# A spiking two-layer block on one core: the first late weight row is turned ahead of tile 0's partial stores

## The chip, the cores and the metric

The kernel runs on one core of one Trainium2 chip. The metric is the device time of one execution in microseconds (us); the kernel before takes 1648.01 us, the median of 3 runs (1647.53 to 1648.13).

## The reference

The input x has T=4 time steps, B=32 samples, C=384 channels and N=196 columns. Cut to what matters:

```python
x0 = x                                   # (4, 32, 384, 196)
h = group_norm(x)                        # per sample, 16 groups
h = batchnorm(h, fc2_gamma, fc2_beta)
h = lif(h)                               # spikes 0/1, state over the 4 time steps
h = einsum('tbcn,hc->tbhn', h, fc1_w) + fc1_b     # first product, H = 1536
h = batchnorm(h, fc1_gamma, fc1_beta)    # over all samples and steps
h = lif(h)
out = einsum('tbhn,ch->tbcn', h, fc2_w) + fc2_b   # second product
return x0 + out
# lif: v += (x - v) / 1.5; s = (v >= 1); v *= 1 - s
```

The names in the reference are swapped: `fc2_gamma` belongs to the first normalisation.

## The kernel before, in words

The samples are cut into 16 tiles of two samples (`G = 16`); one tile has 4 x 392 = 1568 columns per channel (`TN`), 392 (`PN`) per time step. Hidden channels are cut into 12 chunks m of 128. First all of x is read for statistics (until about 107 us of the span). Then the first product runs tile by tile: VectorE makes the spikes of a tile, TensorE (PE) multiplies them with the weight, each chunk as a high and a low half in f16 (`w1_hi`, `w1_lo`), ScalarE copies the product from PSUM into one of four stage buffers, VectorE takes its statistics there, and SP stores it to HBM (`h_spill`). When all is stored and the second normalisation is known, the second phase reads it back, makes the second layer's spikes and does the second product. Each engine's order is written out by hand; engines meet at semaphores.

**The first weight.** Its chunks 0 to 5 are prepared by TensorE transposes. Chunks 6 to 11 are the six "late rows" (`LATE_ROWS`). For late row i ScalarE makes the high half (`round_row`, L636, counted by `w1_high_set`), VectorE the low half (`low_row`, L976, counted by `w1_low_set`), and SP turns them with a transposing DMA (`turn_rows`, L371) in three groups: row 0; rows 1 and 2; rows 3 to 5 (`TURNED`). PE waits for the first group before chunk 6 of tile 0, for the second before chunk 7 and for the third before chunk 9.

**Tile 0's first four chunks** are made in pieces, one per time step and chunk (`FIRST = 4`): PE's L1276, ScalarE's `keep_pieces(t)` (L620, four copies per step, counted by `first_read`), VectorE's statistics on L932 (`count_hidden`). Chunk j goes to stage buffer j, and SP stores it in two parts: `store_pieces(j, 0, T - 1)` for steps 0 to 2 (588 KB), once the third step's copy of chunk j is done, and `store_pieces(j, T - 1, T)` for the last step (196 KB), both on L381 and both counted by `h_stored[j]`.

From chunk 4 on a chunk is copied whole by `keep_hidden` (L581). For chunk 4 that copy overwrites stage buffer 0, so it waits for the product, for chunk 0's statistics and for both parts of chunk 0's store:

```python
act.wait_ge(g1_done, j + 1 - FIRST)
if j >= STAGES:
    act.wait_ge(h_counted, j - STAGES + 1)
    act.wait_ge(h_stored[j % STAGES], 16 * (j // STAGES + 1))
```

PE has two PSUM halves for these products: chunk 4 needs all four copies of step 2 (`first_read` of 12), chunk 5 those of the last step (16), and chunk 6 can begin only when `keep_hidden` of chunk 4 has emptied its half:

```python
if j < FIRST + 2:
    pe.wait_ge(first_read, PIECES - T * (FIRST + 1 - j))
else:
    pe.wait_ge(g1_read, j - 1 - FIRST)
```

The low row's work on VectorE stands in tile 0's loop over chunks, ahead of `count_hidden` of chunk 0 (rows 0 to 2) and of chunk 3 (rows 3 to 5).

Of the kernel before, what the change touches and what calls it, by code (L numbers as in the profile page):

```python
# [14 lines left out]
T, B, C, H, N = 4, 32, 384, 1536, 196  # L15
# [21 lines left out]
LATE_ROWS = HC - EARLY_ROWS  # L37
SPLIT_FIRST = LATE_ROWS // 2
# [30 lines left out]
def pair_of(s):  # L69

    return (s + G - XRING) % G
# [30 lines left out]
def spiking_mlp(nc, x, fc1_w, fc1_b, fc1_gamma, fc1_beta, fc2_w, fc2_b, fc2_gamma, fc2_beta, out):  # L102
    with ExitStack() as ctx:
# [232 lines left out]
        def _(sp):  # L336
# [29 lines left out]
            def turn_rows(i):  # L366
                a, b = TURNED[i]
                at = slice((EARLY_ROWS + a) * 2 * KC, (EARLY_ROWS + b) * 2 * KC)
                sp.wait_ge(w1_high_set, b)
                sp.wait_ge(w1_low_set, b)  # L370
                sp.dma_start_transpose(w1_blocks[:, at, :], w1_split[:, a:b, :].rearrange("p m c -> p (m c)")  # L371
                                       ).then_inc(w1_rows_turned[i], 16)
# [6 lines left out]
            def store_pieces(j, t0, t1):  # L379
                sp.wait_ge(first_read, (t1 - 1) * FIRST + j + 1)  # L380
                sp.dma_start(h_spill[0, j, :, t0 * PN:t1 * PN], stage[:, j, t0 * PN:t1 * PN]).then_inc(h_stored[j], 16)  # L381
# [34 lines left out]
            def store_result(n, t):  # L416
                if t == T - 1:
                    for there, here in zip(last_step_dram(out, n), last_step(resid, n)):
# [3 lines left out]
                             resid[:, n % RESIDS, t * PAIR:(t + 1) * PAIR, :, :].rearrange("p b k n -> p b (k n)")  # L422
                             ).then_inc(stored[n % RESIDS], 16)

            for j in range(FIRST):
                if j == 2:
                    turn_rows(0)
                store_pieces(j, 0, T - 1)
            for j in range(FIRST):
                store_pieces(j, T - 1, T)  # L430
# [18 lines left out]
            for i in range(END_JOBS):  # L449
                s, m = JOBS[LAST * HC + i]  # L450
# [53 lines left out]
        def _(act):  # L504
# [3 lines left out]
            def sum_magnitudes(n, i, first=0, last=None):  # L508

                here, _, rows = w_part(n, i)  # L510
                act.wait_ge(w_loaded[n][i], 16)
                for j, row in list(enumerate(range(rows.start, rows.stop)))[first:last]:
                    if n or row:
                        act.wait_ge(w_summed, n * HC + row)
                    act.activation(magnitudes[n], here[:, j, :], ACT.Abs,
                                   accum_out=tiny[:, n, row:row + 1]).then_inc(w_summed, 1)
# [46 lines left out]
            def normalise(s, e):  # L563
                t, k = e // KC, e % KC
                r, g = s % XRING, pair_of(s)
                act.wait_ge(affine1_ready, 1 if s == 0 else 2 if s < XRING else 3)
                act.wait_ge(x_loaded[r][t], 16 * (G // XRING + s // XRING))
                act.activation(x_ring[:, r, t, :, k, :], x_ring[:, r, t, :, k, :], ACT.Identity,  # L568
                               scale=affine1[:, g, e:e + 1], bias=affine1[:, g, T * KC + e:T * KC + e + 1]
                               ).then_inc(y_act, 1)  # L570
# [45 lines left out]
            def keep_pieces(t):  # L616
                for m in range(FIRST):
                    i = t * FIRST + m
                    act.wait_ge(first_done, i + 1)
                    act.activation(stage[:, m, t * PN:(t + 1) * PN], halves[:, i // T % 2, i % T, :], ACT.Copy  # L620
                                   ).then_inc(first_read, 1)
# [11 lines left out]
            def round_row(i):  # L633
                m = EARLY_ROWS + i
                act.wait_ge(w_scales, 2)
                act.activation(w1_high[:, i, :].rearrange("p (k q) -> p k q", k=KC), w1_by_chunk[:, m, :, :], ACT.Copy,  # L636
                               scale=scale1[:, 0, m:m + 1]).then_inc(w1_high_set, 1)

            for e in range(T * KC // 2):
                normalise(1, e)  # L640
            keep_pieces(2)
            for i in range(SPLIT_FIRST):
                round_row(i)
            keep_pieces(3)
            for e in range(T * KC // 2, T * KC - KC):
# [29 lines left out]
            for i in range(END_JOBS):  # L675
                s, m = JOBS[LAST * HC + i]
# [52 lines left out]
        def _(dve):  # L729
            count = [0]  # L730

            def link(ins):
                count[0] += 1
                ins.then_inc(dve_step, 1)
                dve.wait_ge(dve_step, count[0])
# [10 lines left out]
            def weight_scales(n, sc, first, last):  # L746
                dve.wait_ge(w_summed, n * HC + last)
                big = tiny[:, n, first:last]
                link(dve.tensor_scalar(big, big, 2.0 ** -100, None, ALU.max))
                expo = tiny[:, 2 + n, first:last].bitcast(I32)  # L750
                link(dve.tensor_scalar(expo, big.bitcast(I32), 0x7F800000, None, ALU.bitwise_and))
                link(dve.tensor_scalar(sc[:, 0, first:last].bitcast(I32), expo, -1.0, float(268 << 23), ALU.mult, ALU.add))
                link(dve.tensor_scalar(sc[:, 1, first:last].bitcast(I32), expo, float(-(14 << 23)), None, ALU.add))
                dve.sem_inc(w_scales, 1)
# [169 lines left out]
            def count_hidden(j):  # L924
                s, m = JOBS[j]
                if j >= FIRST:
                    dve.wait_ge(g1_read, j + 1 - FIRST)
                if s == 0:
                    for t in range(T):
                        if j < FIRST:  # L930
                            dve.wait_ge(first_read, t * FIRST + j + 1)
                        ins = dve.bn_stats(h_stats[:, m, t, :], stage[:, j % STAGES, t * PN:(t + 1) * PN])  # L932
                else:
                    for i in range(BLOCKS):
                        ins = dve.bn_stats(h_stats[:, m, T + (s - 1) * BLOCKS + i, :],  # L935
                                           stage[:, j % STAGES, i * BANK:(i + 1) * BANK])
                ins.then_inc(h_counted, 1)
# [35 lines left out]
            def low_row(i):  # L973
                m = EARLY_ROWS + i
                dve.wait_ge(w1_high_set, i + 1)
                dve.scalar_tensor_tensor(out=w1_low[:, i, :].rearrange("p (k q) -> p k q", k=KC), in0=w1_by_chunk[:, m, :, :],  # L976
                                         scalar=scale1[:, 0, m:m + 1],
                                         in1=w1_high[:, i, :].rearrange("p (k q) -> p k q", k=KC),
                                         op0=ALU.mult, op1=ALU.subtract).then_inc(w1_low_set, 1)

            def gather_early(m):

                late = h_triplets[:, m, 2 * EARLY_SETS - 1, :]
                link(dve.bn_aggr(h_moments[:, m, :], h_triplets[:, m, 0:2 * EARLY_SETS, :].rearrange("p s v -> p (s v)")))
                dve.memset(late[:, 0:1], float(EARLY_COLUMNS)).then_inc(early_part, 1)
                dve.tensor_copy(late[:, 1:2], h_moments[:, m, 0:1]).then_inc(early_part, 1)
                dve.tensor_scalar(late[:, 2:3], h_moments[:, m, 1:2], float(EARLY_COLUMNS), None, ALU.mult
                                  ).then_inc(early_part, 1)

            for s in range(LAST - 1):  # L990
                if s == EARLY - 1:
                    dve.wait_ge(par1_loaded, 48)
                    link(dve.tensor_tensor(inv_squared, inv, inv, ALU.mult))
                    link(dve.tensor_scalar(gain, gamma, 1.0 / TAU, None, ALU.mult))
                    link(dve.tensor_tensor(inv_gain, gain, inv, ALU.mult))
                    link(dve.tensor_scalar(offset, beta, 1.0 / TAU, None, ALU.mult))
                for m in range(HC):
                    if s == 0 and m in (0, 3):
                        for i in range(0, SPLIT_FIRST) if m == 0 else range(SPLIT_FIRST, LATE_ROWS):
                            low_row(i)  # L1000
                    count_hidden(JOB[s, m])
                    if s >= EARLY and m % 3 == 2:
                        if s == EARLY and m == 2:
                            dve.wait_ge(h_counted, EARLY * HC)
                        gather_early((s - EARLY) * 4 + m // 3)
                    if s == W2_TILE + 1 and m == 5:
                        weight_scales(1, scale2, 0, KC)
                    if m < LIF1_OPS // 2:
                        lif1(s + 1, 2 * m)
                        lif1(s + 1, 2 * m + 1)  # L1010
                    elif m == LIF1_OPS // 2:
                        fire1(s + 1)
# [68 lines left out]
            for i in range(END_JOBS):  # L1081
                s, m = JOBS[LAST * HC + i]
# [307 lines left out]
```

## Time and profile before

| | |
|---|---|
| median of 3 runs | 1648.01 us (1647.53 to 1648.13) |
| the profiled execution | 1647.3 us, span 1645.5 us |
| PE busy | 1542.3 us (94%), 7334 matmuls |
| VectorE (DVE) busy | 1372.7 us (83%) |
| ScalarE (ACT) busy | 837.2 us (51%) |
| POOL busy | 139.5 us (8%) |
| moved by DMA | 462.33 MB, mean 281 GB/s |
| mean granted clock of PE | 0.982 |

The profile is one execution. Its span is what lies between the first and the last recorded event; the execution's own time is 1.8 us more. Engines work side by side, so the shares don't add up to 100%. "SPq" is SP's queue: the time it takes to issue a DMA; "issue to landing" is from the start of that issue to the DMA's completion. A DMA share of 1 means that all 16 DMA engines are busy.

### The profile page before, as it was taken

The numbers are of one execution on the slowest core, as the hardware profiler recorded it, in microseconds if no ns is written. First come the engines' busy times: TensorE is split into PE (matmuls) and PEld (weight loads), VectorE is DVE, ScalarE is ACT, GpSimd is POOL, SyncE is SP. The second block draws the span as 40 slices with busy tenths as digits, with TensorE's granted clock in tenths as the row PEclk, the third lists the DMA queues.
The fourth block names the chain that finished last, engine by engine and source line by source line (L and its number), as shares of the span: only waits on it lengthen the run. The fifth ranks groups of instructions, "written<-read, shape, count | busy, mean of one in ns | idle before, by whom it ended". The sixth has DMA issues, their size and how long they took to land.

```text
span 1645.5 us, 19227 instructions
## 1 busy us (share of the span) xinstructions
PE 1542.3 (94%) x7334; PEld 720.3 (44%) x7334; DVE 1372.7 (83%) x1923; ACT 837.2 (51%) x778; POOL 139.5 (8%) x114
## 2 busy tenths in 40 slices
PE   0149999999999999999999999999999999999999
PEld 0025444444444444444445544444444444444455
DVE  7999776767677777896998999989989989889951
ACT  1238566665555555553645654455455644454530
POOL 0120000000000000000000111011211110111220
PEclk9669999999999999999999999999999999999999
DMA  9968967778666666547997699999999999999974
GB/s 366 395 235 264 345 260 271 273 277 289 255 240 238 248 269 253 209 201 262 326 331 231 226 342 336 337 285 289 289 316 306 319 336 328 318 292 288 286 207 101
DMA packets 179117, 462.33 MB, mean 281 GB/s; under 512 B 58321, under 2 KB 72401, under 8 KB 179025
## 3 DMA queue, kind: packets, MB, share of 16 engines
q1 hardware_dynamic: 149056, 423.30, 68.6%
q0 software_dynamic: 20128, 35.44, 12.8%
q10 hardware_dynamic: 9840, 2.36, 0.9%
q8 instruction: 57, 0.93, 0.2%
q14 instruction: 36, 0.29, 0.1%
HBM read 264.85 MB, written 192.68 MB: 278 GB/s over the span
## 4 chain that ended last, share of the span: by engine, by line
PE 91%; DMA 3%; SPq 2%; DVE 2%; ACT 1%; issue 0%; ACTq 0%; DVEq 0%
PE psum L1311 44%; PE psum L1333 40%; PE psum L1338 6%; DMA x_mem<-in_x 3%; SPq L344 2%; DVE spikes_mem L768 1%; PE psum L1287 1%; PE psum L1349 1%; ACT x_mem L568 0%; DMA h_spill<-mem 0%; SPq L349 0%; PE psum L1276 0%; ACT mem L620 0%; ACT mem L581 0%; ACT spikes_mem L636 0%
## 5 line engine op out<-in xcount | busy, mean ns | idle before, releaser
L1311 PE MATMUL psum<-mem 128*128 128x512 fp8e4 (+1 forms) x3432 | 733.7, 376 | 1.2 <-ACT mem L581 1.2
L1311 PEld LDWEIGHTS psum<-mem 128*128 128x128 f16 x3432 | 335.3, 98 | 397.0 <-ACT mem L581 2.5
L935 DVE BATCH_NORM_STATS2 mem<-mem 128x6 f32<-128x512 f32 x540 | 337.6, 681 | 148.3 <-ACT mem L581 147.8
L581 ACT ACTIVATE mem<-psum 128x1536 f32<-128x1536 f32 (+1 forms) x188 | 272.7, 1451 | 316.7 <-PE psum L1311 311.0
L594 ACT ACTIVATE x_mem<-x_mem,affine 128x1568 f32<-128x1568 f32 x192 | 310.2, 1686 | 75.9 <-DMA x_mem<-h_spill 70.1
L1041 DVE SCALAR_TENSOR_TENSOR lif_state<-x_mem 128x784 f32<-128x784 f32 x288 | 269.3, 968 | 47.3 <-ACT x_mem L594 46.9
L1044 DVE SCALAR_TENSOR_TENSOR x_mem<-lif_state,x_mem 128x784 f32<-128x784 f32 x288 | 267.7, 968 | 0.6
L1333 PE MATMUL psum<-spikes_mem,w_lo 128*128 128x512 fp8e4 x756 | 204.3, 379 | 0.0
L1333 PE MATMUL psum<-mem,w_hi 128*128 128x512 fp8e4 x756 | 204.3, 379 | 0.0
L1333 PE MATMUL psum<-mem,w_lo 128*128 128x512 fp8e4 x756 | 204.3, 379 | 0.0
L1333 PE MATMUL psum<-spikes_mem,w_hi 128*128 128x512 fp8e4 x756 | 204.3, 379 | 0.0
L703 ACT ACTIVATE mem<-psum,par,scale 128x1372 f32<-128x1372 f32 x42 | 62.5, 1487 | 236.3 <-PE psum L1333 236.3
L1210 POOL DMA_DIRECT2D mem<-in_x x29 | 51.2, 1998 | 1115.2 <-ACT mem L698 565.2
L568 ACT ACTIVATE x_mem<-x_mem,affine 128x392 f32<-128x392 f32 x191 | 130.8, 704 | 12.9 <-issue 12.0
L1333 PEld LDWEIGHTS psum<-spikes_mem,w_lo 128*128 128x128 f16 x756 | 74.0, 98 | 89.2
L1333 PEld LDWEIGHTS psum<-spikes_mem,w_hi 128*128 128x128 f16 x756 | 74.0, 98 | 89.2
L1333 PEld LDWEIGHTS psum<-mem,w_lo 128*128 128x128 f16 x756 | 74.0, 98 | 89.2
L1333 PEld LDWEIGHTS psum<-mem,w_hi 128*128 128x128 f16 x756 | 74.0, 98 | 89.1
L768 DVE BATCH_NORM_STATS2 spikes_mem<-x_mem 128x6 f32<-128x392 f32 x192 | 95.0, 557 | 11.4 <-DMA x_mem<-in_x 10.4
L1056 DVE TENSOR_SCALAR spikes_mem<-x_mem 128x3136 fp8e4<-128x3136 f32 x48 | 84.5, 1796 | 0.4
L1056 DVE TENSOR_SCALAR mem<-x_mem 128x3136 fp8e4<-128x3136 f32 x48 | 84.2, 1796 | 0.0
L1212 POOL DMA_DIRECT2D mem<-in_x x45 | 70.8, 2602 | 0.0
(173 smaller groups left out, 700.6 us busy)
## 6 DMA issues: line engine op xcount, KB each, us to landing
x_mem<-h_spill SPq DMA_DIRECT2D x96, 1568.0 KB, 11.9
h_spill<-mem SPq DMA_DIRECT2D x180, 768.0 KB, 4.2
x_mem<-in_x SPq DMA_DIRECT2D x111, 588.0 KB, 11.5
mem<-in_x POOLq DMA_DIRECT2D x46, 588.0 KB, 11.4
out<-mem SPq DMA_DIRECT2D x46, 588.0 KB, 6.2
h_spill<-mem SPq DMA_DIRECT2D x8, 784.0 KB, 9.7
mem<-in_x POOLq DMA_DIRECT2D x14, 294.0 KB, 6.0
out<-mem SPq DMA_DIRECT2D x14, 294.0 KB, 4.7
```

The source lines that it names most:

```text
L568: act.activation(x_ring[:, r, t, :, k, :], x_ring[:, r, t, :, k, :], ACT.Identity, scale=affine1[:, g, e:e + 1], bias=affine1[:, g, T * KC ...
L581: act.activation(there, here, ACT.Copy).then_inc(g1_read, 1)
L594: act.activation(hid[:, u % UNITS, i, :], hid[:, u % UNITS, i, :], ACT.Identity, scale=affine2[:, 0, m:m + 1], bias=affine2[:, 1, m:m + 1] ...
L768: ins = dve.bn_stats(stats[:, 6 * e:6 * e + 6], x_ring[:, r, t, :, k, :])
L935: ins = dve.bn_stats(h_stats[:, m, T + (s - 1) * BLOCKS + i, :], stage[:, j % STAGES, i * BANK:(i + 1) * BANK])
L1041: ins = dve.scalar_tensor_tensor(out=state, in0=here, scalar=1.0, in1=here, op0=ALU.is_lt, op1=ALU.mult)
L1044: ins = dve.scalar_tensor_tensor(out=after, in0=state, scalar=KEEP, in1=after, op0=ALU.mult, op1=ALU.add)
L1056: dve.tensor_scalar(spikes2[n % 2][:, 2 * q:2 * q + 2, :], hid[:, u % UNITS, :, :], 1.0, None, ALU.is_ge, saturate=False).then_inc(spikes2 ...
L1212: pool.dma_start(resid[:, n % RESIDS, t * PAIR:(t + 1) * PAIR, :, :].rearrange("p b k n -> p b (k n)"), dram(x, t, pair_of(n)), accum_op=A ...
L1311: ins = pe.matmul(here[:, i, :], w[:, m, k, :], spikes1[:, s % SPIKE_RING, k, i * size:(i + 1) * size], start=(n == 0), stop=(n == 2 * KC ...
L1333: ins = pe.matmul(banks[e % 2][:, i, :], w[:, m, k * P:(k + 1) * P], spikes2[n % 2][:, m, i * BANK:(i + 1) * BANK], start=(m == 0 and w is ...
L1338: ins = pe.matmul(by_sample[:, e % 2, t * PAIR:(t + 1) * PAIR, :], w[:, m, k * P:(k + 1) * P], spikes2[n % 2][:, m, t * PN:(t + 1) * PN], ...
```

## The change

SP turns the first late row before any of tile 0's partial stores, and then issues the four stores of steps 0 to 2 one behind the other. ScalarE rounds late row 0 ahead of the copies of step 2, rows 1 and 2 behind them as before. VectorE makes low row 0 where it made rows 0 to 2, and rows 1 and 2 behind the statistics of chunk 0's third time step.

```diff
@@ sync engine
+            turn_rows(0)
             for j in range(FIRST):
-                if j == 2:
-                    turn_rows(0)
                 store_pieces(j, 0, T - 1)
@@ scalar engine
             for e in range(T * KC // 2):
                 normalise(1, e)
+            round_row(0)
             keep_pieces(2)
-            for i in range(SPLIT_FIRST):
+            for i in range(1, SPLIT_FIRST):
                 round_row(i)
             keep_pieces(3)
@@ vector engine, count_hidden, tile 0
                         ins = dve.bn_stats(h_stats[:, m, t, :], stage[:, j % STAGES, t * PN:(t + 1) * PN])
+                        if j == 0 and t == T - 2:
+
+                            for i in range(1, SPLIT_FIRST):
+                                low_row(i)
@@ vector engine, loop over chunks
-                    if s == 0 and m in (0, 3):
-                        for i in range(0, SPLIT_FIRST) if m == 0 else range(SPLIT_FIRST, LATE_ROWS):
+                    if s == 0 and m == 0:
+                        low_row(0)
+                    if s == 0 and m == 3:
+                        for i in range(SPLIT_FIRST, LATE_ROWS):
                             low_row(i)
                     count_hidden(JOB[s, m])
```

How the order moves, engine by engine. First SP, behind the last loads of the first weight (L349). L381 with 1176 columns is a store of steps 0 to 2, with 392 columns one of the last step; L371 turns late rows. The piece of the difference:

```order
 L349 DMA mem<-in_L_conv_fc_w 128x1152 x2
-L381 DMA h_spill<-mem 128x1176 [waits first_read] x2
 L371 DMA_TRANSPOSE mem<-spikes_mem 128x6x128 [waits w1_low_set,w1_high_set]
-L381 DMA h_spill<-mem 128x1176 [waits first_read] x2
+L381 DMA h_spill<-mem 128x1176 [waits first_read] x4
 L381 DMA h_spill<-mem 128x392 [waits first_read] x4
 L371 DMA_TRANSPOSE mem<-spikes_mem 128x12x128 [waits w1_low_set,w1_high_set]
```

The turning of row 0 moves ahead of two stores, which now wait behind it; the four last-step stores and the next turning keep their places.

Next ScalarE, between the normalisation of tile 1 (L568) and the first whole copy (L581). L620 are the copies of a time step, L636 the roundings. Before:

```order
L568 ACTIVATE x_mem<-x_mem,affine 128x2x196 [waits x_loaded1_1,affine1_ready] x3
L620 ACTIVATE mem<-psum 128x392 [waits first_done] x4
L636 ACTIVATE spikes_mem<-mem,scale 128x384 [waits w_scales] x3
L620 ACTIVATE mem<-psum 128x392 [waits first_done] x4
L568 ACTIVATE x_mem<-x_mem,affine 128x2x196 [waits x_loaded1_2,affine1_ready] x3
L581 ACTIVATE mem<-psum 128x1568 [waits h_stored0,h_counted,g1_done]
```

And now (line numbers are lower by one):

```order
L567 ACTIVATE x_mem<-x_mem,affine 128x2x196 [waits x_loaded1_1,affine1_ready] x3
L635 ACTIVATE spikes_mem<-mem,scale 128x384 [waits w_scales]
L619 ACTIVATE mem<-psum 128x392 [waits first_done] x4
L635 ACTIVATE spikes_mem<-mem,scale 128x384 [waits w_scales] x2
L619 ACTIVATE mem<-psum 128x392 [waits first_done] x4
L567 ACTIVATE x_mem<-x_mem,affine 128x2x196 [waits x_loaded1_2,affine1_ready] x3
L580 ACTIVATE mem<-psum 128x1568 [waits h_stored0,h_counted,g1_done]
```

One rounding moves ahead of the four copies of step 2; nothing behind them moves.

Last VectorE, behind the affine parameters of the later tiles (L885). L976, now L980, are the low rows, L932 the statistics. Before:

```order
L885 TENSOR_TENSOR affine<-affine,tiny 128x12x12 [waits dve_step]
L976 SCALAR_TENSOR_TENSOR spikes_mem<-mem,scale,spikes_mem 128x384 [waits w1_high_set] x3
L932 BN_STATS mem<-mem 128x6 [waits first_read] x4
L906 SCALAR_TENSOR_TENSOR mem<-x_mem 128x588 [waits y_act] x2
L932 BN_STATS mem<-mem 128x6 [waits first_read] x4
```

And now:

```order
L885 TENSOR_TENSOR affine<-affine,tiny 128x12x12 [waits dve_step]
L980 SCALAR_TENSOR_TENSOR spikes_mem<-mem,scale,spikes_mem 128x384 [waits w1_high_set]
L932 BN_STATS mem<-mem 128x6 [waits first_read] x3
L980 SCALAR_TENSOR_TENSOR spikes_mem<-mem,scale,spikes_mem 128x384 [waits w1_high_set] x2
L932 BN_STATS mem<-mem 128x6 [waits first_read]
L906 SCALAR_TENSOR_TENSOR mem<-x_mem 128x588 [waits y_act] x2
```

Two low rows and three statistics change places.

## Rows read from the trace of the kernel before

**Rows 1.** Waits of PE over the whole span: total us, times, longest us.

```profile
PE psum L1311 <- ACT mem L581: 1.2, 1, 1.2
```

**Rows 2.** The chain of waits from 141 us to the end: start us, us.

```profile
141.91 614.76 PE psum L1311 x2880
```

**Rows 3.** The chain of waits from 113 to 143 us.

```profile
135.67 4.61 DMA h_spill<-mem
...
140.38 1.49 ACT mem L581
```

**Rows 4.** The timeline of the engines, 128 to 142 us: start us, us.

```profile
129.86 0.31 DVE L885 TENSOR_TENSOR affine<-affine,tiny 128x144 f32<-128x144 f32 x1
129.99 1.61 ACT L620 ACTIVATE mem<-psum 128x392 f32<-128x392 f32 x4
...
131.49 2.21 ACT L636 ACTIVATE spikes_mem<-mem,scale 128x384 f16<-128x384 f32 x3
132.33 2.14 DVE L976 SCALAR_TENSOR_TENSOR spikes_mem<-mem,scale,spikes_mem 128x384 f16<-128x384 f32 x3 [2.16 <-ACT spikes_mem L636]
...
132.56 8.17 PE L1311 MATMUL psum<-mem 128*128 128x392 fp8e4 x48
...
133.58 1.65 ACT L620 ACTIVATE mem<-psum 128x392 f32<-128x392 f32 x4
...
141.91 23.36 PE L1311 MATMUL psum<-mem 128*128 128x392 fp8e4 x139 [1.18 <-ACT mem L581]
```

**Rows 5.** The timeline of SP's queue, 130 to 136 us.

```profile
130.48 0.33 SPq L381 DMA_DIRECT2D h_spill<-mem  x1
...
130.86 0.43 SPq L381 DMA_DIRECT2D h_spill<-mem  x1
...
133.15 1.38 SPq L371 DMA_TRANSPOSE mem<-spikes_mem  x1
134.58 0.57 SPq L381 DMA_DIRECT2D h_spill<-mem  x1
...
135.20 0.42 SPq L381 DMA_DIRECT2D h_spill<-mem  x1
...
135.67 1.01 SPq L381 DMA_DIRECT2D h_spill<-mem  x1
```

**Rows 6.** L381's first four issues in order, to landing; then L371, all three.

```profile
DMA to landing us min/median/max: 2.9/2.9/2.9
...
DMA to landing us min/median/max: 4.1/4.1/4.1
...
DMA to landing us min/median/max: 3.2/3.2/3.2
...
DMA to landing us min/median/max: 4.2/4.2/4.2
...
L371 SPq DMA_TRANSPOSE mem<-spikes_mem x3: 1372/1383/4093, 133.2 to 146.2; - x3
...
DMA to landing us min/median/max: 3.0/4.4/6.0
```

**Rows 7.** Windows: us, busy PE, PEld, DVE, ACT, POOL, PE's clock, DMA share, GB/s.

```profile
136.00:138.00 2.00, 2.00 (x14) 1.16 (x13) 2.00 (x4) 1.04 (x2) 0.00 (x0) 1.00 1.00 398
...
140.00:142.00 2.00, 0.82 (x6) 0.29 (x5) 2.00 (x5) 1.62 (x2) 0.00 (x0) 1.00 1.15 244
142.00:144.00 2.00, 2.00 (x13) 1.16 (x14) 2.00 (x4) 2.00 (x4) 0.00 (x0) 1.00 1.11 340
```

**Rows 8.** The warm-up: PE's timeline at 108.48 us, and windows of 0.2 us.

```profile
108.48 0.40 PE L1251 MATMUL psum<-spikes_mem,quarters 128*128 128x16 f32 x2 [2.03 <-DVE spikes_mem L801]
...
108.70:108.90 0.20, 0.20 (x3) 0.12 (x3) 0.18 (x1) 0.00 (x0) 0.00 (x0) 0.79 0.06 23
108.90:109.10 0.20, 0.20 (x2) 0.00 (x0) 0.20 (x3) 0.00 (x0) 0.00 (x0) 0.50 0.00 0
112.20:112.40 0.20, 0.20 (x3) 0.00 (x0) 0.20 (x3) 0.20 (x1) 0.00 (x0) 0.93 0.00 0
```

## The prediction

> **What bounds the kernel now.** I read the waits of TensorE (PE) first, because PE is busy for 94% of the span. After its warm-up the list has small waits only, and the longest of them in the main loops is one of 1.2 us for ScalarE's copy on L581 [rows 1]. The chain of waits says the same from the other side: from 141.91 us on, PE works 614.76 us of hidden products without a gap, and then goes on to the second product [rows 2]. So the end of the kernel moves one for one with the moment at which PE starts again at 141.91 us. Whatever the change does to the time, it does by moving that restart, or by changing PE's rate after it.
>
> Next I read what made PE stop. The chain before that point goes from a DMA of 4.61 us, issued at 135.67, to the copy on L581 that starts at 140.38 and takes 1.49, and then to PE [rows 3]. That DMA is the last-step store of chunk m=0 of tile 0. I call it L0, and its landing time is 135.67 + 4.61 = 140.28 us. I call the four stores of steps 0 to 2 P0 to P3, the four last-step stores L0 to L3, and the turning of late row 0 TR0. The copy is `keep_hidden` of chunk 4: it overwrites stage buffer 0, so it needs P0 and L0 landed. PE has finished chunks 4 and 5 at 132.56 + 8.17 = 140.73 and starts chunk 6 at 141.91 [rows 4]. From L0's landing to PE's restart it is 1.63 us.
>
> Then I read SP's queue. It issues P0 at 130.48 and P1 at 130.86, waits for the first low row, issues TR0 at 133.15, P2 at 134.58, P3 at 135.20 and L0 at 135.67 [rows 5]. Their times to landing are 2.9, 4.1, 3.2 and 4.2 us for P0 to P3, and 3.0 for TR0 [rows 6]. So P0 lands at 133.38, P1 at 134.96, TR0 at 136.15, P2 at 137.78, P3 at 139.40 and L0 at 140.28. Two stores of 588 KB back to back land 1.58 us apart (P0, P1) and 1.62 apart (P2, P3); L0, a third of their size, lands 0.88 after P3. P1 to P2, with TR0 between them, is 2.82. The DMA share is 1.00 from 136 to 138 us, at 398 GB/s, and over 1 from 140 on [rows 7]. What the reader is to see: L0 is late because of the bytes ahead of it in the queue, not because SP issued it late.
>
> **The change, part by part.**
>
> *ScalarE.* Late row 0 is rounded ahead of the four copies of step 2. The copies began at 129.99 and the three roundings at 131.49, and the next copies at 133.58, so a rounding takes a pitch of (133.58 - 131.49) / 3 = 0.70 us. Now the rounding starts at 129.99 and the copies at 130.69; they end at 130.69 + 1.61 = 132.30. PE needs them for chunk 4, which starts at 132.56 [rows 4]. That is cover of 0.26 us, and I cost the delay at 0 (at most 0.1, since a weight load runs a little ahead of its matmul). All later ScalarE work starts when it did.
>
> *VectorE.* The low row used to start at 132.33, 0.84 after the first rounding. Now it starts at 129.99 + 0.84 = 130.83; VectorE is free from 129.86 + 0.31 = 130.17, and nothing else of it is urgent. The two other low rows now stand behind three of the four statistics of chunk 0, which the copy of chunk 4 also needs. The same seven instructions are issued as before and start 1.50 us earlier, so the statistics end no later, and L0's landing at 140.28 is what that copy waits for. Cost 0.
>
> *SP.* TR0 was issued 0.82 after the low row's start, so now at 131.65. The following store is issued 134.58 - 133.15 = 1.43 later: P0 at 133.08 instead of 130.48, which is **2.60 us later**. From P0 the stores follow with pitches of 0.38, 0.62 and 0.47 as in rows 5, and one, P1 to P2, that I take as 0.5. L0 is issued at 133.08 + 1.97 = 135.05, which is **0.62 us earlier**. That is what the edit does for L0, and it isn't what L0 waits for.
>
> *The DMA queue.* P0 then lands at 133.08 + 2.9 = 135.98, three more stores follow at 1.6, and L0 0.88 behind: 135.98 + 4.80 + 0.88 = **141.66**, against 140.28. The move of L0's landing is +1.38 us. As a cross-check: the old stretch from P0's landing to L0's was 6.90; the turning in its midst cost 2.82 - 1.60 = 1.22 and is now ahead of it; 135.98 + 6.90 - 1.22 = 141.66. The gain is that the queue no longer has the turning in it; the loss is that it stands idle from 131.3 until the turning and P0 come. No row shows four such stores in one go, so the bounds are these. Low: the stores land at the issue rate of SP, so that L0 lands 4.61 after its issue, at 139.66 (-0.62); and since PE's gap is 1.18, nothing can gain more than 1.18. High: P0 takes the 3.2 that P2 took behind a turning, the spacing is 1.62 and L0 takes 1.2 behind four stores: 133.08 + 3.2 + 4.86 + 1.2 = 142.34 (+2.06). I take +1.4, because P0 with an empty queue ahead of it is nearest to the row of P0.
>
> The Trainium skill ("DMA: Bandwidth & Descriptors", section Bandwidth) gives some 358 GB/s as one core's limit towards HBM. The traced spacing of 1.58 us for 588 KB is 381 GB/s, so the trace is above it; by the page's figure a store would take 1.68 us and L0 would land 0.3 later than I say.
>
> *PE.* Restart = 141.66 + 1.63 = 143.29, against 141.91. PE's gap grows from 1.18 to 143.29 - 140.73 = 2.56 us. TR1 and TR2 are issued behind L3 and behind the store of chunk 5, as before. TR2 was issued at 146.2 and landed 6.0 later, at 152.2 [rows 6]; PE came to chunk 9 three chunks of 4.0 us after 141.91, at 153.9. Its predecessors and PE slip together, so I cost it at 0.
>
> *The clock.* A gap of 2.56 us isn't only 1.38 us more idle time. In the warm-up PE stood idle for 2.03 us before 108.48, and its granted clock went from full (2.4 GHz) to half (1.2 GHz) within 108.70 to 108.90, with PE already at work again. It came back within 112.20 to 112.40 [rows 8], about 3.5 us later. The idle stretch of 1.18 us at 140.73 was followed by no fall: the clock was 1.00 from 140 to 144 [rows 7]. The new gap is longer than the one that was followed by a fall. At half clock PE does half the work, so such a stretch costs 3.5 / 2 = 1.75 us; bounds 0 and 1.75. I take 1.7.
>
> **Sum.** The profiled execution took 1647.3 us (span 1645.5); 1.4 for the restart and 1.7 for the clock give 1650.4. The median of the three runs is 0.7 above that execution, so I state the forecast against it: 1648.0 + 3.1 = 1651.1, rounded to 1651.0. A measurement of this kernel can tell 0.2% (3.3 us) from no change; the forecast is just inside that.
>
> **The rivals.**
>
> *No fall of the clock.* All of the above without the half-clock stretch: 1648.0 + 1.4 = 1649.4. For it: the one fall in the warm-up came in a stretch that had little other work before it, and here PE has worked without a pause since 132.56 at least. Against it: the gap is longer. In a sentence by itself: the Trainium skill ("TensorE: Matmul & The Clock Gate", Part 1: The HAM clock gate) says that idle time brings the half-rate state and sustained work releases it, which would make 1651.1 of it; the trace's rows at 108 us agree.
>
> *SP's issue decides, not the bytes.* L0 is issued 0.62 us sooner and lands as long after it as before, at 139.66: 1648.0 - 0.6 = 1647.4; with the whole gap gone 1646.8. For it: SP did stand waiting from 131.3 to 133.15. Against it: the DMA share is full from 136 to 138, and P0 and P1, which used that wait, now don't.
>
> *Slower by over 0.2%.* The turning delays P0 as P2 was delayed (3.2 us) and five transfers in a row land slower, L0 at 142.34: gap 3.24 us, clock fall nearly certain, 1648.0 + 2.1 + 1.75 = 1651.8. It decides from an L0 that lands after 141.9 together with a fall. For it: TR2 took 6.0 to land behind one store. Against it: TR0 moves ahead of the queue here, with nothing in front.
>
> *The change doesn't do what it says.* VectorE or SP is held by something else and TR0 isn't issued before 132.5. Then P0 slips by as much again and L0 too, by up to 0.8: it ends in the slower rival. Nothing in the rows holds either.
>
> **How the numbers follow.** Late landing with a fall: 0.50. Late landing without: 0.25. SP's issue decides, or something near no change: 0.12. The slower rival, with the last one: 0.13. The forecast's own range is 1650.3 to 1651.9. The range reaches down to the middle of the no-change cases, 1647.6, and up to 1652.2. Faster by over 0.2% would need 3.3 us where the gap has 1.18: 0.02, for something unseen. Slower: the slower rival's 0.13 and a fifth of the forecast's 0.50: 0.23. The same: 0.75.
>
> **What would show it.** In the changed profile: TR0 at about 131.7, P0 at 133.1, L0 at 135.1 with a landing time of some 6.6 us instead of 4.6, the copy on L580 (the old L581) at 141.7, PE's wait for it 2.6 us instead of 1.2, and a clock of 0.5 for some 3.5 us soon after. Wrong would be: L0 landing before 140.3, PE's gap under 1.2 us, or a change in the end that PE's gap and the clock don't add up to.

## The result and the profile after

The changed kernel takes 1649.82 us (median of 20 runs, 1648.47 to 1650.89), the kernel before 1647.47 us in the same comparison (20 runs, 1646.45 to 1648.56). The ratio is 1.0014 with a 95% interval of 1.0008 to 1.002. It is slower by 2.35 us, less than the 0.2% that was called the bound of "the same", but clear of noise. The forecast was 1651.0 (range 1647.6 to 1652.2), with 0.75 for "the same". As moves from the kernel before, the forecast is +3.0 us (from 1648.0, the median of 3 runs), the rival without a fall of the clock +1.4, and the measurement +2.35.

The profiled execution took 1649.72 us with a span of 1647.6, against 1645.5 before. The waits of PE over the whole span answer to [rows 1]; columns: total us, times, longest us.

```profile
PE psum L1317 <- ACT mem L580: 3.2, 2, 2.8
```

L1317 and L580 are the old L1311 and L581. The one wait of 1.2 us has become 2.8, and a second one of 0.4 us has come elsewhere (below). The chain of waits around the stop answers to [rows 3]:

```profile
136.44 5.48 DMA h_spill<-mem
141.92 0.02 issue
141.94 0.04 ACTq L575
141.98 0.04 issue
142.02 1.49 ACT mem L580
143.51 0.05 issue
143.56 183.51 PE psum L1317 x882
```

L0 lands at 141.92 (forecast 141.66, before 140.28), and PE restarts at 143.56 (forecast 143.29, before 141.91). That is 1.65 us later. The engines' timeline answers to [rows 4]:

```profile
129.96 0.79 ACT L635 ACTIVATE spikes_mem<-mem,scale 128x384 f16<-128x384 f32 x1
130.66 1.62 ACT L619 ACTIVATE mem<-psum 128x392 f32<-128x392 f32 x4
130.79 0.73 DVE L980 SCALAR_TENSOR_TENSOR spikes_mem<-mem,scale,spikes_mem 128x384 f16<-128x384 f32 x1 [0.66 <-ACT spikes_mem L635]
...
132.54 1.66 PE L1317 MATMUL psum<-mem 128*128 128x392 fp8e4 x9
133.56 1.65 ACT L619 ACTIVATE mem<-psum 128x392 f32<-128x392 f32 x4
...
142.02 1.48 ACT L580 ACTIVATE mem<-psum 128x1568 f32<-128x1568 f32 x1 [5.00 <-DMA h_spill<-mem]
143.56 2.67 PE L1317 MATMUL psum<-mem 128*128 128x392 fp8e4 x15 [2.85 <-ACT mem L580]
```

The rows part of the change does what the working said, within 0.05 us: rounding at 129.96, copies at 130.66, low row at 130.79, chunk 4 on PE at 132.54 (132.56 before), the last step's copies at 133.56 (133.58 before). ScalarE now waits 5.00 us for L0.

SP's queue, against [rows 5]: the turning, P0, P2, P3, L1 and the next turning (L0 is in the chain above).

```profile
131.62 1.34 SPq L371 DMA_TRANSPOSE mem<-spikes_mem  x1
...
133.02 0.56 SPq L381 DMA_DIRECT2D h_spill<-mem  x1
...
134.09 0.99 SPq L381 DMA_DIRECT2D h_spill<-mem  x1
...
135.13 1.27 SPq L381 DMA_DIRECT2D h_spill<-mem  x1
...
138.07 0.84 SPq L381 DMA_DIRECT2D h_spill<-mem  x1
...
140.80 1.47 SPq L371 DMA_TRANSPOSE mem<-spikes_mem  x1
```

The turning is out at 131.62 and P0 at 133.02, as forecast. But P2's issue takes 0.99 us (0.57 before), P3's 1.27 (0.42), L0's 1.20 (1.01), and so L0 is issued at 136.44. That is 0.77 us **later** than before, where 0.62 earlier was forecast. The times to landing of P0, P2 and P3, against [rows 6]:

```profile
DMA to landing us min/median/max: 3.2/3.2/3.2
...
DMA to landing us min/median/max: 5.1/5.1/5.1
...
DMA to landing us min/median/max: 5.6/5.6/5.6
```

So P0 lands at 136.22, P2 at 139.19, P3 at 140.73. P0 to P2 is 2.97 us for two stores, 1.49 each, P2 to P3 is 1.54, P3 to L0 1.19. Windows of 0.5 us, with the columns of [rows 7]:

```profile
131.50:132.00 0.50, 0.50 (x5) 0.29 (x3) 0.50 (x3) 0.50 (x3) 0.00 (x0) 1.00 0.00 0
...
133.00:133.50 0.50, 0.50 (x5) 0.29 (x3) 0.49 (x1) 0.50 (x1) 0.00 (x0) 1.00 1.09 216
...
137.00:137.50 0.50, 0.50 (x5) 0.29 (x3) 0.50 (x2) 0.02 (x1) 0.00 (x0) 1.00 1.07 433
...
143.00:143.50 0.50, 0.00 (x0) 0.00 (x0) 0.00 (x0) 0.50 (x2) 0.00 (x0) 1.00 1.26 103
143.50:144.00 0.50, 0.45 (x3) 0.31 (x4) 0.00 (x0) 0.50 (x1) 0.00 (x0) 1.00 1.25 263
```

Two things are to be seen. The DMA engines still move nothing at 131.5 to 132 us, where the kernel before was at work since about 131.3, and from 133.0 on they are nearly full until after L0. And PE's clock stays at 1.00 through the gap of 2.85 us and after it: in this execution it did not fall.

The other executions say more. Their spans and mean granted clocks, all 20 of the changed kernel, sorted (from the list of runs):

```
span 1646.4 to 1647.6, 10 executions: clock 0.999 (6 times), 0.982 (3), 0.981 (1)
span 1648.1 to 1649.1, 10 executions: clock 0.998 (6 times), 0.997 (1), 0.981 (1), 0.980 (2)
```

Half of the executions are some 1.7 us longer. There are two families of mean clocks, near 0.999 and near 0.982, and within each the clock is lower by about 0.001 in nearly all of the longer executions. A stretch of 3.5 us at half clock takes 0.5 x 3.5 / 1647 = 0.0011 off the mean. The difference between the two families (0.999 and 0.982) is there in the kernel before as well, and costs nothing: the 28 executions of it that were run beside e1 have spans of 1644.9 to 1646.0 at 0.999 and at 0.981 or 0.982 alike. The traces show where it arises: in the profile before (0.982) the clock is 0.50 from about 50 to 105 us, while x is being read and PE has little to do; in the profile after (0.999) it is 1.00 there.

The mean clock alone doesn't prove a fall after the gap. The trace of e5 below has a mean of 0.998 and no such fall: its clock was at half from 111.1 to 117.9 us, ahead of the main loops, where PE wasn't what the kernel waited for. It is the longer span together with the lower clock that points at the gap.

### The profile page after: what moved, and what is told of

It is laid out like the page before. It is cut to its first block, busy times and chain, and to the rows that moved or that the text cites. A ratio compares the mean times of both kernels' runs of the same rounds, so it can differ in the third digit from the quotient of the medians.

```text
span 1647.6 us, 19227 instructions
## 1 busy us (share of the span) xinstructions
PE 1543.3 (94%) x7334; PEld 720.3 (44%) x7334; DVE 1372.3 (83%) x1923; ACT 837.4 (51%) x778; POOL 143.9 (9%) x114
## 4 chain that ended last, share of the span: by engine, by line
PE 91%; DMA 3%; SPq 2%; DVE 2%; ACT 1%; issue 0%; ACTq 0%; DVEq 0%
PE psum L1317 43%; PE psum L1339 40%; PE psum L1344 6%; DMA x_mem<-in_x 3%; SPq L344 2%; DVE spikes_mem L768 1%; PE psum L1293 1%; PE psum L1355 1%; ACT x_mem L567 0%; DMA h_spill<-mem 0%; ACT mem L580 0%; PE psum L1282 0%; SPq L349 0%; ACTq L613 0%; ACT mem L619 0%
## 5 line engine op out<-in xcount | busy, mean ns | idle before, releaser
L1317 PE MATMUL psum<-mem 128*128 128x512 fp8e4 (+1 forms) x3432 | 733.8, 376 | 3.2 <-ACT mem L580 3.2
L1317 PEld LDWEIGHTS psum<-mem 128*128 128x128 f16 x3432 | 335.3, 98 | 399.2 <-ACT mem L580 4.8
L580 ACT ACTIVATE mem<-psum 128x1536 f32<-128x1536 f32 (+1 forms) x188 | 272.7, 1451 | 318.3 <-PE psum L1317 311.0
L1216 POOL DMA_DIRECT2D mem<-in_x x29 | 56.4, 2140 | 1111.0 <-ACT mem L698 565.2
L1218 POOL DMA_DIRECT2D mem<-in_x x45 | 74.3, 2741 | 0.0
```

What stands on the lines that cost most here:

```text
L580: act.activation(there, here, ACT.Copy).then_inc(g1_read, 1)
L1218: pool.dma_start(resid[:, n % RESIDS, t * PAIR:(t + 1) * PAIR, :, :].rearrange("p b k n -> p b (k n)"), dram(x, t, pair_of(n)), accum_op=A ...
L1317: ins = pe.matmul(here[:, i, :], w[:, m, k, :], spikes1[:, s % SPIKE_RING, k, i * size:(i + 1) * size], start=(n == 0), stop=(n == 2 * KC ...
```

## The experiments

**e1: the changed kernel again.** No edit.

> The changed kernel once more, for a second trace and more times. Theory (bytes and clock): L0 lands near 141.9 us, PE's gap ahead of chunk 6 is 2.8 us, and the executions fall into two groups, spans near 1646.9 and near 1648.7, by whether the clock fell after the gap. Rival (no clock effect): one group around 1647.8.

Measured: 1650.62 us (11 runs, 1648.57 to 1650.99), ratio 1.0015 (1.0006 to 1.0024). Two groups again: spans 1646.8 to 1647.4 (4 executions) and 1648.1 to 1649.0 (6), one at 1647.9 between them. In its trace PE's gap is 2.6 us without a fall. The kernel before that ran beside it has a median of 1647.40, so the difference is 3.2 us here; with more than half of the executions in the long group that is what the forecast's +3.0 describes.

**e2: the gap filled with idle work for PE.**

```diff
+                if j == FIRST + 1:
+                    for i in range(24):
+                        ins = pe.matmul(psum[:, 4, PN:512], w1_blocks[:, 0, :], w1_blocks[:, 0, 0:512 - PN],
+                                        start=True, stop=True)
                 ins.then_inc(g1_done, 1)
```

> The changed kernel with 24 idle-filling matmuls of 120 columns behind chunk 5, into unused PSUM columns; they add nothing to the result. Clock theory: L0, the copy of chunk 4 and PE's first product of chunk 6 stay where they are (restart near 143.5 us), but the clock never falls after the gap: all spans in the lower group near 1646.9, median time 1649.0, some 0.8 us under the changed kernel's. Rival (the spread has another cause): median 1649.8 and the same two groups as without the filling.

Measured: 1648.81 us (11 runs, 1648.43 to 1649.25), ratio 1.0008 (0.9999 to 1.0017). The chain shows the same late landing and the same restart:

```profile
136.35 5.24 DMA h_spill<-mem
...
141.70 1.49 ACT mem L580
143.18 0.05 issue
143.23 6.84 PE psum L1317 x40
```

The extra matmuls cut the idle stretch to 1.3 us in the list of PE's waits. All 11 spans are 1646.6 to 1647.4, and all clocks are 0.999, 0.982 or 0.981: the long group is gone. PE did more work and the kernel became 1.8 us faster than e1 at the median. So the idle stretch, by way of the clock, is the cause of the two groups, and the restart without it costs 1648.81 - 1647.40 = 1.4 us.

**e3: SP's part alone.** On the kernel before:

```diff
+            turn_rows(0)
             for j in range(FIRST):
-                if j == 2:
-                    turn_rows(0)
                 store_pieces(j, 0, T - 1)
```

> Only SP's part of the change: the turning ahead of all stores, roundings and low rows as before. The turning then goes out at 133.15 and the first store at 134.55, 1.5 us later than in the changed kernel. Theory (the stores' start and the bytes ahead decide): L0 lands near 143.4, PE restarts near 145.0, gap 4.3 us, restart 3.1 later than in the kernel before; with a fall of the clock nearly every time 1647.5 + 3.1 + 1.7 = 1652.3. Rival (the clock costs nothing): 1650.6. Rival (SP's issue of L0 decides and the queue's load doesn't): L0 issued some 1.3 later than before, 1648.8.

Measured: 1652.92 us (6 runs, 1651.73 to 1653.65), ratio 1.0032 (1.002 to 1.0043). The chain: L0 lands at 142.82 and PE restarts at 144.46.

```profile
137.64 5.18 DMA h_spill<-mem
...
144.46 15.57 PE psum L1310 x76
```

And this time the trace shows the fall. Windows of 1 us:

```profile
142.00:143.00 1.00, 0.00 (x0) 0.00 (x0) 1.00 (x2) 0.08 (x1) 0.00 (x0) 1.00 1.06 358
143.00:144.00 1.00, 0.00 (x0) 0.00 (x0) 0.81 (x2) 1.00 (x1) 0.00 (x0) 0.61 0.96 264
144.00:145.00 1.00, 0.55 (x2) 0.28 (x3) 0.00 (x0) 1.00 (x3) 0.00 (x0) 0.50 1.25 179
145.00:146.00 1.00, 1.00 (x4) 0.46 (x3) 0.88 (x2) 1.00 (x3) 0.00 (x0) 0.50 1.34 350
...
149.00:150.00 1.00, 1.00 (x5) 0.47 (x4) 1.00 (x3) 0.65 (x2) 0.00 (x0) 0.50 1.10 414
150.00:151.00 1.00, 1.00 (x7) 0.60 (x6) 1.00 (x3) 0.00 (x0) 0.00 (x0) 0.98 0.77 236
```

PE starts 4 matmuls per us where it started 8, from 144.46 until just after 150. That stretch of 5.6 us costs 2.8. Restart 2.55 later than before, 2.8 for the clock: 1645.5 + 5.35 = 1650.85, and the span is 1650.8. The landing was 0.6 earlier than I expected (0.3 of it because this execution reached the copies of step 2 at 129.73 instead of 129.99), and the clock cost 1.1 more. The other five executions have spans of 1649.7 to 1651.9; the two shortest, 1649.7 and 1650.1, have a mean clock of 0.998 where another has 0.997, so the length of the fall seems to vary, which no trace shows. The number of the rival in which the queue's load doesn't matter, 1648.8, was missed by far, but L0 was also issued 1.97 us later than before and not 1.3; e5 is what separates the two.

**e4: the rows' part alone.** On the changed kernel:

```diff
-            turn_rows(0)
             for j in range(FIRST):
+                if j == 2:
+                    turn_rows(0)
                 store_pieces(j, 0, T - 1)
```

> Only the roundings' and low rows' part of the change, SP in the order of the kernel before. The first store is issued near 131.2 (its copy is 0.7 later), the turning near 132.1, L0 near 134.9. Theory (bytes): L0 lands near 141.0, PE restarts 0.7 later than before, gap 1.9, the clock falls now and then: 1648.2 to 1649.0. Rival (SP's issue decides): L0 is issued 0.8 earlier and lands as much earlier, 1646.7.

Measured: 1647.40 us (11 runs, 1647.08 to 1648.50), ratio 1.0 (0.9991 to 1.0008). From its trace:

```profile
131.82 2.31 SPq L371 DMA_TRANSPOSE mem<-spikes_mem  x1
...
135.56 4.59 DMA h_spill<-mem
...
141.79 8.35 PE psum L1318 x49
```

The turning goes out 1.3 us earlier than in the kernel before, and its issue takes 2.31 us instead of 1.38. L0 lands at 140.15 and PE restarts at 141.79, within 0.15 us of the kernel before. Both of my numbers missed: the theory had the restart 0.7 later, the rival 0.8 earlier. The start of the first store is later by 0.4 and the hole in the queue before the turning is smaller; together they give nothing. This run doesn't tell the theory from the rival: L0 was issued 0.11 us earlier and landed 0.13 earlier.

**e5: fewer bytes ahead of L0.** On the changed kernel:

```diff
-                store_pieces(j, 0, T - 1)
+                store_pieces(j, 0, T - 1 if j == 0 else 1)
             for j in range(FIRST):
-                store_pieces(j, T - 1, T)
+                store_pieces(j, T - 1 if j == 0 else 1, T)
```

> The changed kernel, but chunks 1 to 3 are stored as step 0 first and steps 1 to 3 later, so only 588 + 3 x 196 KB stand ahead of L0 instead of 4 x 588, with the same issues in the same order and the same bytes in all. Theory (bytes ahead decide): L0 lands 3 x 1.07 us earlier, near 138.7, and PE runs from chunk 5 into chunk 6 without a gap at 140.7; since the turning of rows 1 and 2 still stands behind all the bytes and lands near 145, PE may wait 0.3 to 0.5 ahead of chunk 7 (due at 144.7): 1646.3 to 1646.9, against 1647.4 of the kernel before and 1650 of the change. Rival (SP's issuing of eight stores behind the turning decides): L0 is as late as in the changed kernel, 1649.8.

Measured: 1647.22 us (11 runs, 1646.55 to 1650.18), ratio 1.0 (0.9991 to 1.0009); 3.4 us under e1. The same eight stores are issued in the same order behind the same turning:

```profile
133.61 5.73 SPq L381 DMA_DIRECT2D h_spill<-mem  x8
...
136.38 2.95 DMA h_spill<-mem
```

They take SP 5.73 us instead of 7.64 (e1), and L0 needs 2.95 us to land instead of the 5.25 to 5.53 of the four traces of the changed kernel. From the issue of P0 to L0's landing it is 5.72 us here and 8.65 in e1; L0's issue came 0.6 us sooner after P0, its landing 2.9 sooner. The gap ahead of chunk 6 is gone. PE's list of waits has a new entry, the turning of rows 1 and 2, which lands at 145.89 behind all the bytes while chunk 7 was due at about 145.3:

```profile
PE psum L1317 <- DMA mem<-spikes_mem: 0.7, 1, 0.7
```

The bytes decide, and SP's issue times follow from them. It isn't the number of packets: between 130 and 142 us the four stores of 588 KB in the profile after are 512 packets of over 2 KB, and the four of 196 KB here are 512 packets of under 2 KB, so a store of either size is 128 packets.

One of the 11 executions is not like the others: a span of 1648.4 at a mean clock of 0.979, where the rest have 1644.6 to 1646.5. It has no trace, so whether and after what its clock fell stays open.

**e6: the opposite move.** On the kernel before, the turning behind L0:

```diff
             for j in range(FIRST):
-                if j == 2:
-                    turn_rows(0)
                 store_pieces(j, 0, T - 1)
             for j in range(FIRST):
                 store_pieces(j, T - 1, T)
+                if j == 0:
+                    turn_rows(0)
```

> The kernel before with the opposite move: the turning of row 0 behind L0 (P0 to P3, L0, turning, L1 to L3). Theory (the queue's order and its idle time decide): the stores start at 130.5 with nothing between them, L0 lands at 130.48 + 2.9 + 4.8 + 0.9 = 139.1, the turning near 140.5, just as PE ends chunk 5 at 140.7; the gap is 0 to 0.2 us: 1646.3. Rival (the turning is now the late one): it lands after 141.5 and PE waits for it as it waited for the copy, 1647.4 or more.

Measured: 1646.24 us (11 runs, 1645.76 to 1647.18), ratio 0.9992 (0.9983 to 1.0001). ScalarE's copy of chunk 4 starts at 138.74, the gap ahead of chunk 6 is gone, and the turning is in time. The new wait is the one of e5, ahead of chunk 7:

```profile
138.74 1.48 ACT L581 ACTIVATE mem<-psum 128x1568 f32<-128x1568 f32 x1 [1.73 <-DMA h_spill<-mem]
```

```profile
PE psum L1311 <- DMA mem<-spikes_mem: 0.5, 1, 0.5
```

**e8: steps 0 and 1 stored early.** On the changed kernel:

```diff
-            turn_rows(0)
             for j in range(FIRST):
-                store_pieces(j, 0, T - 1)
+                store_pieces(j, 0, T - 2)
+            turn_rows(0)
             for j in range(FIRST):
-                store_pieces(j, T - 1, T)
+                store_pieces(j, T - 2, T)
```

> The changed kernel with the partial stores cut in the middle: steps 0 and 1 of the four chunks are stored first, while the DMA engines stand idle (their copies are done by 125.3 us), then the turning, then steps 2 and 3. Theory: L0 (392 KB now) is issued near 134.1 behind an empty queue and lands near 137, all later stores and turnings land earlier, PE has no gap ahead of chunk 6 and none later: 1647.4 - 1.2 = 1646.2, and one narrow group of times. Rival (something else holds the copy of chunk 4 or PE, such as the statistics): a gap of 0.5 us or more stays, 1646.9 or more.

Measured: 1646.00 us (11 runs, 1645.62 to 1646.55), ratio 0.9991 (0.9982 to 1.0). This is the fastest of all, 1.5 us under the kernel before that ran beside it (27 runs, and the fastest of them, 1646.65, is slower than all 11 of these) and 3.8 under the changed one, with the narrowest spread. SP's queue and the chain:

```profile
123.45 2.38 SPq L381 DMA_DIRECT2D h_spill<-mem  x4
131.33 1.34 SPq L371 DMA_TRANSPOSE mem<-spikes_mem  x1
133.80 2.33 SPq L381 DMA_DIRECT2D h_spill<-mem  x4
136.25 2.50 SPq L371 DMA_TRANSPOSE mem<-spikes_mem  x1
```

```profile
132.42 17.68 PE psum L1317 x106
```

Half of the bytes leave from 123.45 us on, when the DMA engines had nothing to do, and PE's list has no wait for L580 or a turning at all: from chunk 4 on it runs without a gap.

**e9: the same on the kernel before,** roundings and low rows in their old order:

```diff
             for j in range(FIRST):
-                if j == 2:
-                    turn_rows(0)
-                store_pieces(j, 0, T - 1)
+                store_pieces(j, 0, T - 2)
+            turn_rows(0)
             for j in range(FIRST):
-                store_pieces(j, T - 1, T)
+                store_pieces(j, T - 2, T)
```

> The kernel before with the stores cut in the middle as in e8, roundings and low rows in their old order. It tells whether the change's part on ScalarE and VectorE gives anything. Theory (only L0's landing counts): the turning goes out at 133.1 instead of 131.6 and L0 near 134.6, it lands near 138, still ahead of the 139.2 at which the copy of chunk 4 would have to start; PE has no gap and the time is e8's, 1646.0. Rival (the earlier row is needed): L0 lands after 139.2 and a gap of 0.3 to 1 us stays, 1646.3 to 1647.0.

Measured: 1646.52 us (11 runs, 1645.62 to 1647.35), ratio 0.9994 (0.9984 to 1.0003). PE has no gap here either. Its median span is 1644.3 against 1644.1 of e8, and its median time 0.5 us longer; what the earlier row is worth is less than these runs can tell.

**e10 and e11: two more traces of the changed kernel.** No edit.

> One more look at the changed kernel, to catch an execution in which the clock falls. Clock theory: where the span is 1648 or more, the granted clock is 0.5 for some 3.4 us after PE's gap at 140.7 us and PE is about 1.7 us further behind afterwards; where it is near 1647 the clock stays at 1. Rival: a long span with the clock at 1 throughout.

> A second look at the changed kernel with the same expectation: a span of 1648 or more with the clock at 0.5 for some 3.4 us after the gap, or a span near 1647 with the clock at 1 there; the rival expects a long span without a fall.

Measured: spans 1646.9 and 1646.7 (1648.98 and 1648.46 us), gaps of 2.9 us each, no fall of the clock after them. With the profile after and e1 these are four traces of the changed kernel, all of the short group. A trace of its long group is missing.

## Why the prediction was right

*What bounds the kernel.* Right. PE's restart ahead of chunk 6 sets the end. In the profile after it moved by 1.65 us, and in e2, without the clock's effect, the time moved by 1.4.

*ScalarE and VectorE at no cost.* Right: all four moments were met within 0.05 us, and e4, which has these edits alone, gives a ratio of 1.0.

*SP issues L0 0.62 us earlier.* This step failed. I took the issue pitches of the kernel before, 0.38 to 0.62 us, as a property of the instruction. With four stores and a turning under way they are 1.04 (P2 to P3) and 1.31 (P3 to L0), and L0 left 0.77 later. It didn't harm the sum, because the sum didn't rest on it: L0's landing was built from the landings ahead of it. e5 shows both sides at once: with fewer bytes ahead, issues and landing get shorter together.

*The DMA queue, +1.38 us.* Right in mechanism and nearly in size: +1.64 by the traces. P0 took the 3.2 that was my upper bound rather than 2.9, and P3 to L0 took 1.19 rather than 0.88, also my upper bound; the three stores between were faster (4.51 us instead of 4.80). e3 moves the same stores another 1.2 us later and L0 lands 0.9 later; e6 takes the turning and the wait for it out from among the stores ahead of L0, and the gap is gone.

*The clock, 1.7 us.* The mechanism was right, the weight was not. The forecast's point had a fall in the typical execution. By the groups of spans it comes in about half of them: 10 of 20, and about 6 of 11 in e1. With 1.65 for the restart and half of 1.7 for the clock one gets 1647.5 + 2.5 = 1650.0, and the median was 1649.8. The 0.25 that I gave to "no fall" should have been near one half, and the forecast lower by 1 us. The median of 1649.8 lies below my own range for the late landing with a fall (1650.3 to 1651.9) and between the medians of the two groups, 1649.1 and 1650.6. That it landed nearer to the forecast's +3.0 than to the +1.4 of the rival without a fall is in part luck: with the executions so evenly divided the median could have come out as either group's.

The reason that I gave for a fall was also thinner than it looked. I compared the new gap with one row, the idle 2.03 us of the warm-up. The changed kernel's own warm-up has two shorter waits, and the clock is at half soon after them, from about 110.8 to 114.2 us. Its waits, and a window:

```profile
PE psum L1257 <- DVE spikes_mem L801: 1.1, 1, 1.1
PE psum L1257 <- DVE spikes_mem L813: 0.6, 1, 0.6
```

```profile
112.00:112.50 0.50, 0.50 (x2) 0.00 (x0) 0.48 (x4) 0.50 (x2) 0.00 (x0) 0.50 0.00 0
```

And in e1, e4 and e8 waits of 1.1 to 1.2 and 0.6 us at the same place are followed by no fall (the clock had come back to full only at 107.6 to 108.0 us there). So the length of the longest single gap doesn't tell whether the clock falls; I had the direction right from a comparison that the other traces don't bear out.

That the clock is the cause is shown by e2, where the long group vanishes; the fall itself is in the trace of e3. That a trace of the changed kernel shows it remains open.

The Trainium skill ("TensorE: Matmul & The Clock Gate", Part 1: The HAM clock gate) has idle time bring the half-rate state and sustained work release it. The trace of e3 agrees with that: half the clock from 143.2 us, inside the gap, and the full clock again from 150.0, after 5.6 us of work. The spans add that a gap of 2.6 to 2.9 us is followed by a fall in some executions and not in others.

*The rivals.* "SP's issue decides" is out by e5, and by the profile after itself: it had L0 land 4.6 us after its issue, and it took 5.48. e4 doesn't bear on it. "Slower by over 0.2%" asked for L0 after 141.9 and a fall; L0 did land at 141.92, the fall came in half the executions, and the long group (a median of 1650.6 us) is 0.2% above the kernel before, at the bound. e3 is what that rival looks like: ratio 1.0032.

*The second wait of 0.4 us* in the profile after, at 335 us, follows 3.9 us in which ScalarE's queue did nothing on L613. It isn't in the other three traces of the changed kernel. Its cause is open.

## What to carry to other kernels

When a store or load is late, add up the bytes ahead of it in the queue and look for the stretch in which the queue stood empty; here the landing moved with those bytes (e5) and with the moment at which the first of them started (e3). A step meant to let the last store out sooner held back the first of the four earlier stores by 2.5 us, and the last store landed 1.6 us later. Cutting the stores so that half of the bytes left in an idle stretch gave 1.5 us. And a gap on TensorE can cost more than its length: price it with and without a fall of the clock, and compare the spans and mean clocks of many executions, since one trace may show either. A lower mean clock counts only with a longer span: it can come from a stretch in which PE wasn't awaited.

## What was not expected of the hardware

- SP's time to issue one and the same store grew from 0.33 to 0.57 us with little under way to 0.99 to 1.27 us behind a loaded queue; a turning's went from 1.34 to 2.31 (e4) and 2.57 us (e6).
- After the gap of 4.1 us in e3 the clock stayed at half for some 6.8 us, from about 143.2 to 150, and cost 2.8 us, against 3.5 us after the idle 2.03 us of the warm-up [rows 8]. The warm-ups of e2 and e3 (109.1 to 115.9 us) and of e5 (111.1 to 117.9) have stretches of 6.8 us as well, after waits of 1.8 us or less.
- By the groups of spans, a gap of 2.6 to 2.9 us was followed by a fall in about half of the executions, though in none of the four traced; 1.3 us left by the filling matmuls of e2 in none of 11.
